# Switch experts as three fp32r products of leading parts and remainders, the next expert's weights split meanwhile

## The diff under test

In the stage of the switch experts each factor is written as a leading part in fp32r and the remainder, also in fp32r, and a product becomes three: lead by lead, remainder by lead, lead by remainder. ScalarE writes the leading parts of the weights, in four quarters of 128x1024 per expert, VectorE the remainders, for the next expert during steps 2 to 5 of this one; the rows are split where they leave PSUM, the hidden values by a cast and a subtraction on VectorE behind the ReLU. Products go over 490 columns in place of 512. The bias products go; the second bias is added as the result leaves PSUM. The fp32 weights lie in one buffer, loaded when the expert before is split. The loops over experts are written out, and the transposes of the next expert stand in the middle of an expert. Lines that go are marked by "..."; they stand in the kernel above.

```diff
--- before.py
+++ after.py
@@ -2881,7 +2881,7 @@
                                                 bounds_check=EX * SLOT - 1, oob_is_err=False).then_inc(scattered, 16)
                     pool.wait_ge(scattered, 16 * NT)
...
+        switch_experts(K, "s3_", a, buf, ybuf, SLOT, ROOM, EX, F, (0, 232, ET))
         S2 = Stage(K, "sc_")
         with S2.ctx:
             y = S2.sb("y", [P, NT, D])
@@ -2915,115 +2915,195 @@
                         link(dve.tensor_tensor(K.X[:, tiles, :], K.X[:, tiles, :], y[:, tiles, :], ALU.add))
...
+def switch_experts(K, name, a, buf, ybuf, SLOT, ROOM, EX, F, side):
     nc = K.nc
     S = Stage(K, name)
     R = SLOT // 128
     H = F * 128
+    USED = ROOM + ROOM % 2
+    PARTS = [(r, min(128, USED - r * 128)) for r in range(R)]
+    FULL = USED // 128
+    PRODUCTS = ((0, 0), (1, 0), (0, 1))
     with S.ctx:
...
+        w1 = [[S.sb(f"w1{x}{i}", [128, 2, H], fp32r) for x in "lr"] for i in range(2)]
+        w2 = [[S.sb(f"w2{x}{i}", [128, F, D], fp32r) for x in "lr"] for i in range(2)]
+        raw = [S.sb(f"raw{k}", [128, 2 * H]) for k in "12"]
         c1 = [S.sb(f"c1{i}", [128, F]) for i in range(2)]
...
+        c2 = [S.sb(f"c2{i}", [128, D]) for i in range(2)]
         rows = [S.sb(f"rows{i}", [128, R, D]) for i in range(2)]
...
+        rowsT = [[S.sb(f"rowsT{x}{i}", [128, 2, USED], fp32r) for x in "lr"] for i in range(2)]
+        hid = [[S.sb(f"hid{x}{i}", [128, USED], fp32r) for x in "lr"] for i in range(2)]
+        whole = [S.sb(f"whole{i}", [128, USED]) for i in range(2)]
         res = [S.sb(f"res{i}", [128, R, D]) for i in range(2)]
...
+        T = S.ps("T", [128, 2, 512])
+        hp = [S.ps(f"hp{i}", [128, 512]) for i in range(2)]
+        y = S.ps("y", [128, R, 512])
         loaded = [S.sem(f"ld{i}") for i in range(2)]
         stored = [S.sem(f"st{i}") for i in range(2)]
...
+        turned, rows_led, rows_split, led, split = (S.sem(x) for x in ("tr", "rl", "rs", "le", "sp"))
+        h_done, h_led, h_whole, h_split, y_done, ready = (S.sem(x) for x in ("hd", "hl", "hw", "hs", "yd", "rd"))
+        blank, weights_in = S.sem("bl"), S.sem("wi")
+        def quarter(e, i, x):
+            k, h = i // 2, i % 2
+            if x is None:
+                return raw[k][:, h * H:(h + 1) * H]
+            return w1[e % 2][x][:, h, :] if k == 0 else w2[e % 2][x][:, h * (F // 2):(h + 1) * (F // 2), :].rearrange("p f n -> p (f n)")
         with nc.Block() as block:
             @block.gpsimd
             def _(pool):
+                for x in res:
+                    pool.memset(x[:, FULL, :], 0.0).then_inc(blank, 1)
                 scatter_pairs(K, pool, *side)
             @block.sync
             def _(sp):
...
+                def load(e):
+                    at = loaded[e % 2]
                     await_(sp, y_done, (e - 1) * F)
...
+                    sp.dma_start(rows[e % 2][:, :, :], buf[e * SLOT:(e + 1) * SLOT, :].rearrange("(r p) n -> p r n", p=128)).then_inc(at, 16)
+                    sp.dma_start(c1[e % 2][:, :], a["L1_ffn_b1"][e].rearrange("(f p) -> p f", p=128), allow_slow_non_contiguous=True).then_inc(at, 16)
+                    sp.dma_start(c2[e % 2][:, :], a["L1_ffn_b2"][e].partition_broadcast(128)).then_inc(at, 16)
+                def store(e):
                     sp.wait_ge(ready, e + 1)
...
+                    sp.dma_start(ybuf[e * SLOT:(e + 1) * SLOT, :].rearrange("(r p) n -> p r n", p=128), res[e % 2][:, :, :]).then_inc(stored[e % 2], 16)
+                def weights(e):
+                    await_(sp, split, 4 * e)
+                    sp.dma_start(raw[0][:, :].rearrange("p (k f) -> p k f", k=2), a["L1_ffn_w1"][e].rearrange("(k p) f -> p k f", p=128)).then_inc(weights_in, 16)
+                    sp.dma_start(raw[1][:, :].rearrange("p (f n) -> p f n", f=F), a["L1_ffn_w2"][e].rearrange("(f p) n -> p f n", p=128)).then_inc(weights_in, 16)
+                load(0)
+                weights(0)
+                load(1)
+                weights(1)
+                for e in range(EX):
+                    if e + 2 < EX:
+                        weights(e + 2)
+                    store(e)
+                    if e + 2 < EX:
+                        load(e + 2)
                 for u in range(2):
                     sp.wait_ge(stored[u], 16 * (EX // 2))
             @block.tensor
             def _(pe):
...
+                def turn_(e):
+                    pe.wait_ge(loaded[e % 2], 48 * (e // 2 + 1))
+                    await_(pe, rows_split, e)
+                    await_(pe, rows_led, e)
                     for k in range(2):
...
+                        for r, n in PARTS:
+                            ins = pe.transpose(T[:, k, r * 128:r * 128 + n], rows[e % 2][0:n, r, k * 128:(k + 1) * 128], K.ident[0:n, 0:n])
                     ins.then_inc(turned, 1)
...
+                def hidden(e, f):
+                    g = e * F + f
+                    if f == 0:
+                        pe.wait_ge(split, 4 * (e + 1))
+                        pe.wait_ge(rows_split, e + 1)
+                    await_(pe, h_whole, g - 1)
+                    for i, (x, v) in enumerate(PRODUCTS):
                         for k in range(2):
...
+                            ins = pe.matmul(hp[g % 2][:, 0:USED], w1[e % 2][x][:, k, f * 128:(f + 1) * 128], rowsT[e % 2][v][:, k, :],
+                                            start=(i == 0 and k == 0), stop=(i == 2 and k == 1))
+                    ins.then_inc(h_done, 1)
+                def outward(e, f):
+                    g = e * F + f
+                    pe.wait_ge(h_split, g + 1)
+                    if f == 0:
+                        await_(pe, ready, e)
+                    for r, n in PARTS:
+                        for i, (x, v) in enumerate(PRODUCTS):
+                            ins = pe.matmul(y[0:n, r, 0:D], hid[g % 2][x][:, r * 128:r * 128 + n], w2[e % 2][v][:, f, :],
+                                            start=(f == 0 and i == 0), stop=(f == F - 1 and i == 2))
+                    ins.then_inc(y_done, 1)
+                turn_(0)
+                for e in range(EX):
+                    for f in range(F):
+                        hidden(e, f)
+                        if f > 0:
+                            outward(e, f - 1)
+                        elif e > 0:
+                            outward(e - 1, F - 1)
+                        if f == F // 2 and e + 1 < EX:
+                            turn_(e + 1)
+                outward(EX - 1, F - 1)
             @block.scalar
             def _(act):
...
+                def lead(e, i):
+                    if i == 0:
+                        act.wait_ge(weights_in, 32 * (e + 1))
+                    act.activation(quarter(e, i, 0), quarter(e, i, None), ACT.Copy).then_inc(led, 1)
+                def copy(e):
+                    await_(act, h_done, (e - 1) * F)
                     act.wait_ge(turned, e + 1)
...
+                    act.activation(rowsT[e % 2][0][:, :, :], T[:, :, 0:USED], ACT.Copy).then_inc(rows_led, 1)
+                copy(0)
+                for i in range(4):
+                    lead(0, i)
+                for e in range(EX):
                     for f in range(F):
...
+                        g = e * F + f
+                        await_(act, h_split, g - 1)
+                        act.wait_ge(h_done, g + 1)
+                        act.activation(whole[g % 2][:, :], hp[g % 2][:, 0:USED], ACT.Relu, bias=c1[e % 2][:, f:f + 1]).then_inc(h_whole, 1)
+                        if e + 1 < EX and 2 <= f < 6:
+                            lead(e + 1, f - 2)
+                        if e + 1 < EX and f == 6:
+                            copy(e + 1)
             @block.vector
             def _(dve):
...
+                def rest(e, i):
+                    dve.wait_ge(led, 4 * e + i + 1)
+                    dve.tensor_tensor(quarter(e, i, 1), quarter(e, i, None), quarter(e, i, 0).bitcast(fp32), ALU.subtract).then_inc(split, 1)
+                def copy(e):
+                    dve.wait_ge(rows_led, e + 1)
+                    dve.tensor_tensor(rowsT[e % 2][1][:, :, :], T[:, :, 0:USED], rowsT[e % 2][0][:, :, :].bitcast(fp32), ALU.subtract).then_inc(rows_split, 1)
+                def finish(e):
+                    await_(dve, stored[e % 2], 16 * (e // 2))
                     dve.wait_ge(y_done, (e + 1) * F)
...
+                    wide = [128, FULL, D]
+                    dve.tensor_tensor(res[e % 2][:, 0:FULL, :], y[:, 0:FULL, 0:D], over(c2[e % 2][:, :].unsqueeze(1), wide), ALU.add)
+                    n = USED - FULL * 128
+                    dve.tensor_tensor(res[e % 2][0:n, FULL, :], y[0:n, FULL, 0:D], c2[e % 2][0:n, :], ALU.add).then_inc(ready, 1)
+                copy(0)
+                for i in range(4):
+                    rest(0, i)
+                dve.wait_ge(blank, 2)
+                for e in range(EX):
+                    for f in range(F):
+                        g = e * F + f
```

(89 more changed lines are left out.)

## The program it belongs to

```python
def _L1_ffn_ref(h, gate_w, gate_b, w1, b1, w2, b2):
    T, E, D = 3125, 8, 256
    C = max(1, math.ceil(1.25 * T / E))            # 489
    ...
    buf = jnp.zeros((E, C, D), dtype=h.dtype).at[idx, pos_safe].set(x, mode='drop')
    hmid = jax.nn.relu(jnp.einsum('ecd,edf->ecf', buf, w1) + b1[:, None, :])
    ybuf = jnp.einsum('ecf,efd->ecd', hmid, w2) + b2[:, None, :]
    y_tok = ybuf[idx, pos_g] * (prb * kept)[:, None]
    ...
```

## Baseline

| | |
|---|---|
| time, median of 3 runs | 6318.16 us (6308.97 to 6327.38) |
| the profiled execution: its time, its span | 6310.46 us, 6308.7 us |
| TensorE busy with products | 4232.6 us (67% of the span) |
| VectorE, ScalarE, GpSimd busy | 3775.0, 1675.1, 3007.6 us |
| switch experts: first issue of GpSimd's stores to issue of the last result's store | 4271.5 to 4543.9 us |
| TensorE busy from 4320 to 4400 us, granted clock | 77.19 us of 80, 1.00 |
| ScalarE's ReLU of a step, 128x512 | 0.69 us |
| granted clock from 4275 to 4290 us, from 4290 to 4320 us | 0.50, 0.98 |
| DMA from 4275 to 4290 us, while two experts' weights arrive | 284 GB/s |

### Its profile

One profiled execution on the slowest core, in us unless ns is written; L12 is line 12 of the kernel. 1 busy time (PEld: TensorE's weight loads), 2 busy tenths in 40 slices (PEclk: granted clock), 3 DMA queues, 4 the chain that ended last, 5 costly groups with the idle time before them and its releaser, 6 DMA issues. The chain is left out here.

```text
span 6308.7 us, 78796 instructions
## 1 busy us (share of the span) xinstructions
PE 4232.6 (67%) x24756; PEld 3682.5 (58%) x24756; DVE 3775.0 (60%) x8196; ACT 1675.1 (27%) x2189; POOL 3007.6 (48%) x2769
## 2 busy tenths in 40 slices
PE   0125787888546989952888862658749796289865
PEld 0114666666435888842766751655439696278864
DVE  7874888878514445442888873530178686743434
ACT  2312333333212222200222220111126464512211
POOL 0004777777554777204888753537437372320000
PEclk9757898999866999975889985778969897689977
DMA  9313555555402222114777761013212121001100
GB/s 108 4 31 117 176 181 176 179 175 179 137 15 68 63 61 56 27 50 140 238 231 238 245 204 39 14 38 97 78 48 78 57 76 41 14 5 66 60 13 23
DMA packets 544885, 606.13 MB, mean 96 GB/s; under 512 B 257025, under 2 KB 456877, under 8 KB 543214
## 3 DMA queue, kind: packets, MB, share of 16 engines
q1 hardware_dynamic: 400793, 340.34, 20.2%
q0 software_dynamic: 143808, 262.13, 14.1%
HBM read 409.18 MB, written 212.53 MB: 99 GB/s over the span
## 5 line engine op out<-in xcount | busy, mean ns | idle before, releaser
L637 POOL DMA_INDIRECT dense<-copies,cell x784 | 878.2, 1120 | 611.1 <-issue 329.3
L1386 POOL DMA_INDIRECT m_got<-mB,m_at x392 | 414.1, 1056 | 140.3 <-issue 140.3
L975 POOL DMA_INDIRECT t_trec<-natural,edge x392 | 399.3, 1019 | 153.7 <-issue 119.2
L1386 POOL DMA_INDIRECT m_got<-mA,m_at x392 | 402.1, 1026 | 134.3 <-issue 121.7
L1561 PE MATMUL m_prod<-m_W,m_xT 128*128 128x256 f32 x1568 | 392.6, 393 | 0.0
L1561 PEld LDWEIGHTS m_prod<-m_W,m_xT 128*128 128x128 f32 x1568 | 282.8, 190 | 78.4 <-issue 47.6
L1921 PE MATMUL t_hp<-t_T,t_w1l 128*128 128x320 f32 x1280 | 289.9, 314 | 28.4 <-DVE t_c2b L1854 25.3
L2337 POOL DMA_INDIRECT a_got<-aKV,idx x256 | 265.2, 1036 | 76.7 <-issue 76.7
L1838 DVE CAST t_hidl<-t_hid 128x640 fp32r<-128x640 f32 x160 | 84.6, 529 | 334.1 <-ACT t_hid L1969 331.4
L1515 ACT ACTIVATE m_act<-m_pre 128x1024 f32<-128x1024 f32 x98 | 103.6, 1057 | 679.6 <-DVE m_pre L1453 679.6
L1551 PE MATMUL m_tp<-ident,m_xn 128*128 128x128 f32 x784 | 129.9, 320 | 221.6 <-DVE m_xn L1493 221.0
(11 more groups left out here) (774 smaller groups left out, 14062.5 us busy)
## 6 DMA issues: line engine op xcount, KB each, us to landing
sums<-a_out SPq DMA_DIRECT2D x49, 1088.0 KB, 6.2
sums<-m_out SPq DMA_DIRECT2D x98, 512.0 KB, 3.7
dense<-m_blank SPq DMA_DIRECT2D x196, 195.3 KB
s_w<-in_L_ffn_w SPq DMA_DIRECT2D x16, 1024.0 KB
g1b_count<-dense SPq DMA_DIRECT2D x75, 183.1 KB
g2b_count<-dense SPq DMA_DIRECT2D x75, 183.1 KB
rec<-t_trec POOLq DMA_DIRECT2D x28, 476.0 KB
dense<-copies,cell POOLq DMA_INDIRECT x784
```

Of the source, the lines that this page charges most:

```text
L637: pool.indirect_dma_start(K.dense[k], bass.IndirectOffsetOnAxis(ap=K.cell[k][:, t:t + 1], axis=0), K.copies[:, t:t + 1], None, bounds_chec ...
L975: pool.indirect_dma_start(self.got[slot][:, j, :], None, self.K.natural, bass.IndirectOffsetOnAxis(ap=self.K.edge[:, t:t + 1], axis=0)).th ...
L1386: pool.indirect_dma_start(got[slot][m][:, j, :], None, tables[m], bass.IndirectOffsetOnAxis(ap=at[slot][:, j, c:c + 1], axis=0)).then_inc( ...
```

## Timing with the edit

Run time went down by 0.75%.

| | before | changed |
|---|---|---|
| time, median of 4 runs | 6313.91 us | 6268.05 us (6266.69 to 6271.95) |
| ratio to before, 95% interval | | 0.9925 [0.9908, 0.9942] |
| span of the profiled execution | 6308.7 us | 6265.0 us |
| first of the 160 stores issued | 4271.5 us | 4271.9 us |
| last result begins to leave PSUM | 4542.7 us | 4480.5 us |

A forecast was written before the change was run, and what follows sets the result against it. TensorE was taken to bound the stage: first product at 4289, plus 180 us of steps and 25 us of overhead, puts the last copy at 4494 us, 49 us earlier, so 6268 us was predicted, between 6250 and 6292 us.

The forecast's parts named there:

- main cause: Switch experts' stage: TensorE's step falls from 3.45 to 2.8 us with fp32r products, 64 steps from 221 to 180 us.
- two terms: Switch experts' stage: 25 us stay beside the steps; the last copy, at 4494 us, still comes behind GpSimd's last store.
- The overhead around the steps: Switch experts' stage: of 36 us outside steady steps 25 stay, in transposes, copy waits, a slow clock and a longer tail.
- The step that failed: End of the switch experts' stage: last copy starts at 4494 us, 49 us earlier, still behind GpSimd's last store at 4480.2 us.
- The rival of the forecast: Switch experts' steps: ScalarE and VectorE pace each at 4.2 us, 48 us more, kernel some 6360 us; chance of slower 0.04.

## Afterwards

### Why the prediction gave the right time, and what in it was wrong

The kernel went from 6313.9 to 6268.05 us, and 6268 us had been forecast. The direction and its main cause were right, but that the figure was hit to the microsecond is luck: it rests on two terms that were wrong and cancel.

- **The main cause was named rightly.** The kernel is faster because TensorE, which ended the stage of the switch experts, needs less time there: from the stage's first store to the last result 208.7 us in place of 271.1. Three fp32r products in place of each fp32 product bring 35.4 of these 62.4 us. A step had taken 3.45 us and takes 2.76 (forecast: 2.8); with fp32 products put back into the changed kernel and all else left, a step takes 3.37 us and the kernel 6288 us, so in time the form is worth 20 of the 46 us, with GpSimd's stores ending the stage. The other 27 us belong to the rest of the change (490 columns, no bias products, transposes placed between steps, loops written out) and were not told apart.
- **The overhead around the steps was put too high.** 25 us were forecast beside the 64 steps, after 36 us before. From the first product (4288.9 us, forecast 4289) to the last result 191.6 us passed, of which 64 x 2.76 = 177 us are steps: 15 us are left. So the result came at 4480.5 us and not at 4494. Behind the first expert the transposes took 1.0 us per expert, where about 2 had been forecast, and the wait for the result's copy 0.5 us.
- **The step that failed: that the last result would still come after GpSimd's last store.** The forecast took the 160 stores of a later layer as fixed, with the last one issued at 4480.2 us, and let the result end the stage. The last store was issued at 4498.4 us and ended the stage, 17 us after the transfer of the last result was issued. With a third of the products left out, the result came 37 us earlier still and the kernel took 6270 us. With 14 of the stores issued in an earlier stage, where GpSimd idled, the kernel took 6247.6 us.
- **Why GpSimd became slower.** The change gave VectorE remainders to compute, subtractions of 1.2 us with both inputs in SBUF. A store that begins within one ends about 0.85 us after it: 1.96 us in place of 0.98 us at worst, and 16.2 us over all stores, casts and the shorter subtractions included. With one of the two inputs of the weights' remainders taken from PSUM, at the same length and count, the stores' sum fell from 172.7 to 161.2 us, and the first gather behind the stage came 14.6 us sooner after the stage's start, 3.4 us of it by a shorter pause between two stores, whose cause isn't shown.
- **The profile before had told of it.** Before the change the same stores took 978 ns in this stage, where VectorE did 8 copies in all. The profile's row for all 784 gives 878.2 us, 1120 ns each; without this stage's 156.5 us the other 624 take 1157 ns each. Of the 111 us that these took beyond 978 ns each, 104 us fell to stores that ended 0.83 to 0.87 us after the end of a VectorE operation that ended while they ran, as in the changed kernel. At their price 160 stores are 29 us longer, more than came (16.2 us). The forecast used the quiet stage's figure for a stage that the change made busy.
- **How the errors cancel.** The result came 13.5 us earlier than forecast, the stores ended the stage instead, and the first gather came at 4505.5 us. 4494 us and the 6.3 us from last result to first gather before would have put it at 4500. The 5 us between were made up by the time before, 6318.2 us when the forecast was made (three runs) and 6313.9 us with a fourth.

The rival of the forecast, that ScalarE and VectorE pace each step at 4.2 us (48 us more, which on 6318 us makes 6366 and not the 6360 that it gave), did not come about: TensorE waited less than 2 us in the whole stage for split hidden values, and was busy for 186.3 of 192 us between 4290 and 4482 us. In a step with weights to split VectorE works 0.42 + 0.67 + 1.22 = 2.31 us, less than the 2.76 us of TensorE.

### What to carry to other kernels

When a change shortens the engine that ends a stage, the next one to end it is the figure to forecast, and at the load that it will then meet: look up what the same instruction costs in stages where its neighbours are as busy as they are going to be. Work placed beside a stage because it was free there should be counted again after the stage has become shorter; moving 14 stores to another stage was worth nearly half as much as the whole change. Where GpSimd's issues of transfers matter, VectorE's operations with two SBUF inputs, and casts from SBUF to SBUF, cost it time that no row of VectorE shows.

### What the runs showed of the hardware

- An indirect store issued by GpSimd that begins inside a VectorE operation with two SBUF inputs, or a cast from SBUF to SBUF, ends 0.84 to 0.86 us after that operation, and alone takes 0.98 us. So what it waits for comes some 0.13 us after its start, and a store that began with less than that left of the operation lost nothing to it. A subtraction with one input in PSUM left it at 0.98 us.
- Who comes first matters: 17 stores of the changed kernel that began at most 0.04 us behind the start of a subtraction of 128x490 took 0.98 us, and the subtraction then took 0.72 to 0.74 us in place of 0.67.
- It acts the other way later in a store too: the cast of 128x490 takes 0.42 us alone. 14 of the 64 took 0.54 to 0.67 us; all of them began 0.30 to 0.43 us before the end of a store, as at 4300.76 us in the changed kernel. Casts that began elsewhere inside a store kept to 0.42 us.

```profile
4300.76 0.58 DVE L3097 CAST s_hidl<-s_whole 128x490 fp32r<-128x490 f32 x1 [0.52 <-ACT s_whole L3064]
```

- Three fp32r products of 256 columns took 3 x 0.12 = 0.36 us where one fp32 product took 0.43 us, and over 490 columns a product went from 0.82 to 3 x 0.23 us. So writing a product as three gained only a sixth of its time.
